# Twelve middle rounds of a five-engine pipeline: a register loop over pairs of rounds against the same rounds written out

## The chip, the core and the metric

The kernel runs on one core of a Trainium2 chip. A core has five engines with an instruction stream each: TensorE (PE: matmuls, with the loading of weights shown apart as PEld), VectorE (DVE), ScalarE (ACT), GpSimd (POOL) and SyncE (SP), which here only issues DMAs. The engines meet at semaphores. The metric is the device time of the whole program in microseconds, as the median of several executions; a smaller one is better. TensorE's clock has two levels, 1.2 and 2.4 GHz, and the trace shows which share of full speed was granted in any stretch (1.00 is 2.4 GHz, 0.50 is 1.2 GHz).

## What is computed

Sixteen sequences of 256 tokens, 256 wide, go through two layers. A layer is a cross attention on a context and a block with self attention and experts:

```python
x = x + _L0_xattn_ref(ctx_1024, ctx_1024, _layernorm(x, axis=-1), ...)
x = x + _L0_ffn_ref(_layernorm(x, axis=-1), ...)      # 32 heads of 8, then an expert by position
x = x + _L1_xattn_ref(_layernorm(x, axis=-1), ctx_1024, ...)
x = x + _L1_ffn_ref(_layernorm(x, axis=-1), ...)      # 16 heads of 16, then top-2 routed experts
```

All of it up to the router's logits is local to a sequence. Only the last part, the routed experts of the second layer, needs all tokens at once.

## The kernel before

`program` calls `layers`, which is everything up to the logits, and then `experts`, the routed part with loops of its own. Only `layers` matters here.

`layers` is a pipeline over the 16 sequences, in **rounds**. In round r the kernel works on several sequences at once: the linear parts of the first attention and of the first self attention of sequence r+1 and the last linear parts of sequence r-2 (`lin1`), the middle part of sequence r-1 (`lin2`), the 32 narrow heads of sequence r (`h0`) and the 16 wider heads of sequence r-2 (`h1`). Rounds run from -1 to 17, 19 in all. Rounds 2 to 14 have every part in them; rounds -1, 0, 1 and 15, 16, 17 lack some.

The order of the steps within a round is the string `ORDER` (line 115), the same for each engine. Each letter is a thread: S is scores, T the turning of maxima, E exponentials, V values, P is `lin2` and Q is `lin1`. `schedule` (line 118) makes each engine's threads for a round and steps through the string. All engines run the same string, and every hand-over between them is a semaphore wait on a value that depends on the round.

`schedule` emits rounds -1, 0 and 1 one by one, then rounds 2 to 13 as a hardware loop `fori` over r = 2, 4, ..., 12 whose body is two rounds, and then rounds 14 to 17 one by one. So the loop has six passes and five jumps back, at the ends of rounds 3, 5, 7, 9 and 11. In the body r is a register: wait values (`now`, line 38, computes one into a register) and a few addresses are computed on each engine at each pass. The two parities are needed since some buffers alternate (`X1`, `Y`, `X3`, `VA[8]`).

At the end of a round and at the start of the next, the following steps matter:

- The last letters of `ORDER` hold the last steps of P and Q: the products of `wD_wk`, `wD_wq` and `wD_wv` (line 576 with those names; keys, queries and values of the wider heads of sequence r-1) and those of `wB_wq` and `wB_wv`. DVE and ACT split keys and queries into parts, and SP writes the parts to DRAM (`put`, line 356) and reads them back in stacked form into `KS` and `QS` (`fetch`, line 362).
- The first steps of a round on PE are the transposes of `CXA` (line 569) and of the head outputs `OS` (line 700), and then the first `scores` product (line 625), which waits for `KS` and `QS` of the wider heads. It is these that SP fetched at the end of the round before.
- The first step of a round on DVE is `moments` of the new sequence (line 924, `bnA`).

Of the kernel before, what the change touches and what calls it, by code (L numbers as in the profile page):

```python
# [99 lines left out]
def idle(n):  # L100

    return iter([0] * n)
# [12 lines left out]
ORDER = "QQPSPPSPQTSPETSETPSVEPTSTEQVSETQSETPQSVPSETPSQESPSQVPTSPQSETPSPEPSQVETPEPVESQTPESPSQEVPETSQPQESPVEQTPSQVEPQETPSVEPTEPEQVEQV"  # L115


def schedule(fori, n, threads):

    def round_(r, par, b=True, p=True, a=True, d=True):
        running = threads(r, par, b, p, a, d)
        for name in ORDER:
            next(running[name])

    round_(-1, 1, b=False, p=False, d=False)
    round_(0, 0, p=False, d=False)
    round_(1, 1, d=False)
    with fori(2, n - 3, 2) as r:
        round_(r, 0)
        round_(r + 1, 1)
    round_(n - 2, 0)
    round_(n - 1, 1, a=False)
    round_(n, 0, b=False, a=False)
    round_(n + 1, 1, b=False, p=False, a=False)  # L140


def layers(nc, a, out, scratch, sem, ident, ones, cst, logits, bank):
    B, S, D = a["x"].shape
    NE, _, FD = a["L0_ffn_w1"].shape
    DC, FC = D // P, FD // P
    assert S == 2 * P and DC == 2 and FC == 8 and B % NE == 0 and B % 2 == 0
# [8 lines left out]
    with ExitStack() as stack:  # L156
# [158 lines left out]
        def _(sp):  # L315
# [99 lines left out]
            def lin2(b, par):  # L415
# [28 lines left out]
                    fetch(16, b, c)  # L444
                yield

            schedule(sp.Fori, B, lambda r, par, b, p, a_, d: {
                "S": idle(N_SCORE), "T": idle(N_TURN), "E": idle(N_EXP), "V": idle(N_VALUE),
                "P": lin2(r - 1, 1 - par) if p else idle(N_LIN2), "Q": lin1(r + 1, r - 2, par, a_, d)})
            sp.wait_ge(s_store, 16 + B * 32)  # L450
# [4 lines left out]
        def _(g):  # L455
# [68 lines left out]
            def lin2(b, par):  # L524
# [25 lines left out]
                yield  # L550
                yield from idle(3)

            schedule(g.Fori, B, lambda r, par, b, p, a_, d: {
                "S": idle(N_SCORE), "T": idle(N_TURN), "E": idle(N_EXP), "V": idle(N_VALUE),
                "P": lin2(r - 1, 1 - par) if p else idle(N_LIN2), "Q": lin1(r + 1, r - 2, par, a_, d)})

# [2 lines left out]
        def _(t):  # L559
# [232 lines left out]
            def lin2(b, par):  # L792
# [88 lines left out]
                product(6, zTP, wD["wv"]).then_inc(*E.tick("v"))  # L881
                yield

            schedule(t.Fori, B, threads)


        @block.vector
        def _(v):
# [262 lines left out]
                x.then_inc(*dve["D1"].tick("v"))  # L1151
                yield

            schedule(v.Fori, B, threads)


        @block.scalar
        def _(s_):
# [146 lines left out]
                    yield  # L1305
                yield

            schedule(s_.Fori, B, threads)


def experts(nc, a, out, scratch, sem, ident, ones, cst, logits, bank):
# [449 lines left out]
```

## Time and profile before

| | |
|---|---|
| median of 3 runs | 2341.23 us (2328.07 to 2344.63) |
| the profiled execution | 2332.09 us, span 2330.3 us |
| PE busy | 1990.7 us, 85% |
| DVE, ACT, POOL busy | 1356.4, 1049.8, 500.4 us |
| mean granted TensorE clock | 0.918 |

The span falls into the setup (to about 30 us), the rounds (to about 1805 us) and the routed experts (the rest). Full rounds take a little over 100 us each. A row of waits names who waited, for whom, the total in us, the number of times and the longest. A row of a timeline has the start, the duration, engine, line, operation, tiles and count, and in brackets the idle time of the engine just before it with what ended it; "issue" there means that the engine waited for nothing that the profile shows. A row of a table by stretches has start and end, length, busy time of PE, PEld, DVE, ACT and POOL with the number of instructions, the granted clock, the DMA engines' share and GB/s.

### The profile page before, as it was taken

The numbers are of one execution on the slowest core, as the hardware profiler recorded it, in microseconds if no ns is written. First come the engines' busy times: TensorE is split into PE (matmuls) and PEld (weight loads), VectorE is DVE, ScalarE is ACT, GpSimd is POOL, SyncE is SP. The second block draws the span as 40 slices with busy tenths as digits, with TensorE's granted clock in tenths as the row PEclk, the third lists the DMA queues.
The fourth block names the chain that finished last, engine by engine and source line by source line (L and its number), as shares of the span: only waits on it lengthen the run. The fifth ranks groups of instructions, "written<-read, shape, count | busy, mean of one in ns | idle before, by whom it ended". The sixth has DMA issues, their size and how long they took to land. (4 is left out here: it accounts for less than half of the span.)

```text
span 2330.3 us, 42953 instructions
## 1 busy us (share of the span) xinstructions
PE 1990.7 (85%) x13779; PEld 1480.5 (64%) x13779; DVE 1356.4 (58%) x3560; ACT 1049.8 (45%) x2004; POOL 500.4 (21%) x413
## 2 busy tenths in 40 slices
PE   5689999999999999999999999989865007999997
PEld 4456666676666667666666766666553007999996
DVE  2345666675666667566666756656523505676664
ACT  0244556465555646555564655556422003333332
POOL 1102121220212122121212212120120271322222
PEclk8689999999999999999999999999986558999998
DMA  5222352524335241433525243251211444434333
GB/s 164 73 72 77 106 167 69 156 67 136 96 104 162 75 155 67 136 97 103 163 73 155 67 136 100 90 161 66 87 35 63 158 134 125 87 78 120 78 83 71
DMA packets 223826, 245.30 MB, mean 105 GB/s; under 512 B 13098, under 2 KB 214763, under 8 KB 223616
## 3 DMA queue, kind: packets, MB, share of 16 engines
q1 hardware_dynamic: 211280, 226.58, 30.9%
q0 software_dynamic: 12336, 16.10, 4.0%
q8 instruction: 110, 1.80, 0.3%
q14 instruction: 100, 0.82, 0.1%
HBM read 158.24 MB, written 85.33 MB: 105 GB/s over the span
## 5 line engine op out<-in xcount | busy, mean ns | idle before, releaser
L957 DVE TENSOR_REDUCE MX<-bank 128x2 f32<-128x512 f32 x768 | 493.5, 684 | 267.0 <-PE bank L625 265.8
L1184 ACT ACTIVATE PT<-bank 128x512 f32<-128x512 f32 x768 | 416.7, 596 | 217.8 <-PE bank L662 215.2
L625 PE MATMUL bank<-KS,QS 32*128 32x256 f32 (+1 forms) x1536 | 206.5, 349 | 68.6 <-DMA QS<-q_dram 50.3
L625 PEld LDWEIGHTS bank<-KS,QS 32*128 32x128 f32 (+1 forms) x1536 | 123.6, 199 | 158.2 <-issue 80.4
L677 PE MATMUL bank<-PT,VA 128*32 128x256 f32 x3072 | 213.1, 396 | 11.7 <-ACT PT L1184 10.1
L662 PE MATMUL bank<-QM,KS 32*128 32x256 f32 (+1 forms) x1536 | 192.4, 328 | 12.3 <-ACT PT L1184 11.5
L1542 ACT ACTIVATE hid<-bank,b1T 128x512 f32<-128x512 f32 x128 | 87.9, 687 | 234.9 <-issue 188.8
L662 PEld LDWEIGHTS bank<-QM,KS 32*128 32x128 f32 (+1 forms) x1536 | 118.3, 189 | 110.4 <-issue 83.8
L1453 POOL DMA_INDIRECT out_dram<-yo,rows x64 | 107.1, 1674 | 290.8 <-DMA out_dram<-yo,rows 135.0
L477 POOL TENSOR_TENSOR rrB<-uwB,cst 128x4 f32<-128x4 f32 x16 | 16.3, 1017 | 610.2 <-DVE uwB L932 610.2
L1509 PE MATMUL bank<-W2h,hTh 128*128 128x256 f32 x512 | 145.4, 284 | 0.0
L1509 PE MATMUL bank<-W2h,hTl 128*128 128x256 f32 x512 | 144.1, 282 | 0.0
L1509 PE MATMUL bank<-W2l,hTh 128*128 128x256 f32 x512 | 143.9, 281 | 0.0
L677 PEld LDWEIGHTS bank<-PT,VA 128*32 128x32 f32 x3072 | 82.5, 111 | 92.6 <-issue 35.0
L1196 ACT ACTIVATE OS<-bank 128x256 f32<-128x256 f32 x192 | 73.8, 384 | 141.6 <-PE bank L677 141.3
L828 PE MATMUL bank<-W,HT 128*128 128x256 f32 x512 | 125.4, 388 | 0.0
L978 DVE TENSOR_TENSOR QM<-QS,bank 128x256 fp32r<-128x256 f32 x256 | 106.4, 416 | 32.5 <-PE bank L642 32.2
L576 PE MATMUL bank<-qTP,W 128*128 128x256 f32 x512 | 124.5, 386 | 0.0
L642 PE MATMUL bank<-cst,MT 128*128 128x128 f32 x512 | 111.5, 301 | 5.3 <-DVE QM L978 2.7
L1477 PE MATMUL bank<-cst,xg 128*128 128x128 f32 x136 | 18.5, 282 | 110.6 <-DMA xg<-slots_dram 110.6
L828 PEld LDWEIGHTS bank<-W,HT 128*128 128x128 f32 x512 | 92.3, 190 | 20.3 <-issue 6.2
L576 PEld LDWEIGHTS bank<-qTP,W 128*128 128x128 f32 x512 | 92.2, 190 | 18.6 <-issue 6.2
(277 smaller groups left out, 3890.2 us busy)
## 6 DMA issues: line engine op xcount, KB each, us to landing
W<-in_L_ffn_w_dram SPq DMA_DIRECT2D x54, 1024.0 KB, 7.4
KS<-k_dram SPq DMA_DIRECT2D x64, 512.0 KB, 5.3
QS<-q_dram SPq DMA_DIRECT2D x64, 512.0 KB, 5.8
xg<-slots_dram SPq DMA_DIRECT2D x18, 520.0 KB
slots_dram<-zeros SPq DMA_DIRECT2D x16, 520.0 KB, 4.0
k_dram<-qTQ SPq DMA_DIRECT2D x64, 128.0 KB, 2.4
q_dram<-pTQ SPq DMA_DIRECT2D x64, 128.0 KB, 5.4
k_dram<-PRP SPq DMA_DIRECT2D x64, 128.0 KB
```

The lines of the kernel that those rows point to most:

```text
L576: i = mm(halves(b)[:, o, :], lhsT[:, c, o * P:(o + 1) * P], rhs[:, c, :], start=c == 0, stop=last and c == 1)
L625: x = mm(halves(u)[:, r, :], Q[strip, slot, r * P:(r + 1) * P], K[strip, slot, :], start=True, stop=True)
L642: x = t.transpose(bank[4][:, D + r * P:D + (r + 1) * P], MT[h.width][:, slot % 2, r, :], ident)
L662: x = mm(halves(2 + u)[:, kc, :], K[strip, slot, kc * P:(kc + 1) * P], QM[strip, slot % 2, :], start=True, stop=True)
L677: x = mm(bank[4][SLOT * j:SLOT * (j + 1), 0:D], V[:, kc, n * per:n * per + SLOT], PT[:, n % 8, kc, :], start=kc == 0, stop=kc == 1, tile_p ...
L828: x = mm(halves(7)[:, r, :], HT[:, f, r * P:(r + 1) * P], W2[:, f, :], start=f == 0, stop=f == FC - 1)
L957: v.tensor_reduce(MX[:, slot % 2, j, :], halves(u), AX, ALU.max, negate=True).then_inc(h.maxed, 1)
L978: v.tensor_tensor(QM[:, slot % 2, :], QS[h.width][:, slot, :].bitcast(F32), bank[4][:, D:2 * D], ALU.add).then_inc(h.shifted, 1)
L1184: s_.activation(PT[:, n % 8, :, :], halves(2 + n % 2), ACT.Exp, scale=h.scale).then_inc(h.exp, 1)
L1453: g.indirect_dma_start(out=out, out_offset=bass.IndirectOffsetOnAxis(ap=rows_[j % 2][:, r:r + 1], axis=0), in_=yo[j % 2][:, r, :], in_offs ...
L1509: x = mm(bank[YB[r]][:, 0:D], hT[p][:, f, r * P:(r + 1) * P], W2S[i][q][:, f, :], start=(n, f) == (0, 0), stop=(n, f) == (len(TERMS) - 1, ...
L1542: s_.activation(hid[:, f % 4, :], bank[HB[f % 4]][:, :], ACT.Relu, bias=b1T[:, bass.ds(e, 1), f]).then_inc(s_hid, 1)
```

## The change

`schedule` no longer takes the engine's loop and goes over rounds 2 to 13 in Python, so the twelve rounds stand one behind the other in each engine's program. r is then a number: wait values and addresses become constants. The order of the steps, the waits, the buffers and the data moved are the same.

```diff
-def schedule(fori, n, threads):
+def schedule(n, threads):
...
-    with fori(2, n - 3, 2) as r:
+    for r in range(2, n - 3, 2):
         round_(r, 0)
         round_(r + 1, 1)
...
-            schedule(sp.Fori, B, lambda r, par, b, p, a_, d: {
+            schedule(B, lambda r, par, b, p, a_, d: {
...
-            schedule(t.Fori, B, threads)
+            schedule(B, threads)
```

The last line stands for the same edit on the four other engines. The instructions in the program show it in two places. Names in them are tiles; "x4" counts equal instructions in a row. First TensorE at the end of the loop's body, in the program before; the row behind the branch is round 14, the first after the loop:

```order
L662 MATMUL bank<-QM,KS 128x256 x4
L576 MATMUL bank<-wD_wv,nTP 128x256 x4
L662 MATMUL bank<-QM,KS 128x256 x4
L576 MATMUL bank<-nTQ,wB_wq 128x256 x4
L677 MATMUL bank<-PT,VA 32x256 x8
L662 MATMUL bank<-QM,KS 128x256 x4
L576 MATMUL bank<-wB_wv,nTQ 128x256 x4
L677 MATMUL bank<-PT,VA 32x256 x8
L134 REGISTER_ALU
L134 COMPARE_AND_BRANCH
L569 MATMUL bank<-cst,CXA 128x128 x4
```

The branch goes back to the body's head, which in the program before reads on TensorE:

```order
L709 ISA
L569 MATMUL bank<-cst,CXA 128x128 x4
L285 ISA
L795 REGISTER_ALU
L700 MATMUL bank<-cst,OS 128x128 x4
L40 ISA
L621 ISA
L625 MATMUL bank<-KS,QS 128x256 x4
L700 MATMUL bank<-cst,OS 128x128 x4
L285 REGISTER_ALU
```

The same place on TensorE in the changed program, at the step from round 3 to round 4:

```order
L576 MATMUL bank<-nTQ,wB_wq 128x256 x4
L677 MATMUL bank<-PT,VA 32x256 x8
L662 MATMUL bank<-QM,KS 128x256 x4
L576 MATMUL bank<-wB_wv,nTQ 128x256 x4
L677 MATMUL bank<-PT,VA 32x256 x8
L569 MATMUL bank<-cst,CXA 128x128 x4
L700 MATMUL bank<-cst,OS 128x128 x4
L625 MATMUL bank<-KS,QS 128x256 x4
```

The matmuls stand in the same order; the branch and the register instructions between them are gone. In the loop's body TensorE has 128 REGISTER_ALU and 32 ISA rows, VectorE 183 and 44, ScalarE 142 and 33, GpSimd 11 and 22, SyncE 21 and 34 (some of VectorE's are computing instructions). Second, SyncE at the end of the body before, where the fetches are issued:

```order
L356 DMA q_dram<-cTP 8x16x256 x4
L40 REGISTER_ALU
L356 DMA q_dram<-cxTP 8x16x256 x2
L40 REGISTER_ALU
L40 ISA
L362 DMA KS<-k_dram 128x4x256
L362 DMA QS<-q_dram 128x4x256
L362 DMA KS<-k_dram 128x4x256
L362 DMA QS<-q_dram 128x4x256
L40 REGISTER_ALU
L356 DMA q_dram<-pTQ 16x8x256 x4
```

In the changed program these DMAs follow each other in the same order, without the four rows of registers between them.

## Rows read from the trace of the kernel before

**Rows 1.** The page's busy line, and its two queues that carry instructions.

```profile
PE 1990.7 (85%) x13779; PEld 1480.5 (64%) x13779; DVE 1356.4 (58%) x3560; ACT 1049.8 (45%) x2004; POOL 500.4 (21%) x413
...
q8 instruction: 110, 1.80, 0.3%
q14 instruction: 100, 0.82, 0.1%
```

**Rows 2.** Busy time by stretch: all rounds of the loop, 2 to 13.

```profile
236.81:1458.16 1221.35, 1154.68 (x8450) 820.23 (x8449) 794.86 (x2160) 686.21 (x1357) 244.44 (x204) 0.97 0.36 114
```

**Rows 3.** What TensorE waited for in the same stretch, the three largest rows.

```profile
PE bank L625 <- DMA QS<-q_dram: 25.0, 9, 4.0
PE bank L569 <- issue: 19.4, 5, 4.4
PE bank L662 <- ACT PT L1184: 5.1, 12, 0.5
```

**Rows 4.** Timeline of TensorE where round 12 begins, behind a jump back.

```profile
1253.78 1.07 PE L677 MATMUL bank<-PT,VA 128*32 128x256 f32 x16
1258.27 0.65 PE L569 MATMUL bank<-cst,CXA 128*128 128x128 f32 x4 [3.42 <-issue]
1258.76 0.75 PE L700 MATMUL bank<-cst,OS 128*128 128x128 f32 x4
1259.72 0.80 PE L625 MATMUL bank<-KS,QS 64*128 64x256 f32 x4 [0.21 <-DMA QS<-q_dram]
```

**Rows 5.** Timeline of TensorE where round 13 begins, inside the body.

```profile
1356.11 1.07 PE L677 MATMUL bank<-PT,VA 128*32 128x256 f32 x16
1357.11 0.66 PE L569 MATMUL bank<-cst,CXA 128*128 128x128 f32 x4
1357.61 0.60 PE L700 MATMUL bank<-cst,OS 128*128 128x128 f32 x4
1361.33 0.69 PE L625 MATMUL bank<-KS,QS 64*128 64x256 f32 x4 [3.12 <-DMA QS<-q_dram]
```

**Rows 6.** By stretch: wD_wv product to next round's first score, over the five jumps back.

```profile
430.26:444.45 14.19, 10.28 (x74) 6.87 (x73) 4.73 (x15) 6.02 (x13) 2.31 (x3) 0.96 0.68 202
...
1246.10:1259.72 13.62, 9.99 (x75) 6.60 (x73) 4.56 (x15) 6.01 (x13) 1.03 (x1) 0.98 0.65 204
sum 71.63, PE 51.45 PEld 34.70 DVE 22.95 ACT 30.10 POOL 9.72; mean PE 10.29 PEld 6.94 DVE 4.59 ACT 6.02 POOL 1.94
```

**Rows 7.** The same over the eight steps without a jump, into rounds 2 to 14.

```profile
1348.43:1361.33 12.90, 9.78 (x74) 6.59 (x73) 5.08 (x16) 6.06 (x13) 3.51 (x3) 1.00 0.69 223
1448.98:1462.69 13.71, 9.78 (x74) 6.60 (x73) 5.08 (x16) 6.02 (x13) 3.51 (x3) 1.00 0.73 224
sum 106.49, PE 78.24 PEld 52.78 DVE 40.63 ACT 48.38 POOL 28.10; mean PE 9.78 PEld 6.60 DVE 5.08 ACT 6.05 POOL 3.51
```

**Rows 8.** By stretch: first score to wD_wv product, the five rounds behind a jump.

```profile
444.45:532.48 88.03, 85.42 (x633) 60.96 (x633) 61.50 (x166) 51.14 (x101) 18.07 (x15) 0.99 0.32 100
...
sum 441.63, PE 431.19 PEld 308.13 DVE 309.26 ACT 255.75 POOL 92.20; mean PE 86.24 PEld 61.63 DVE 61.85 ACT 51.15 POOL 18.44
```

**Rows 9.** The same for the loop's seven other rounds (last, sum), and for round 14.

```profile
1361.33:1448.98 87.65, 85.80 (x633) 61.16 (x633) 60.91 (x164) 51.13 (x101) 16.86 (x14) 0.98 0.31 99
sum 615.31, PE 603.59 PEld 431.21 DVE 427.09 ACT 357.94 POOL 118.04; mean PE 86.23 PEld 61.60 DVE 61.01 ACT 51.13 POOL 16.86
...
1462.69:1552.44 89.75, 88.40 (x632) 63.02 (x632) 61.26 (x164) 51.02 (x101) 18.05 (x15) 0.94 0.27 89
```

**Rows 10.** By stretch: slow-clock spells of rounds 13, 14; second halves of rounds 12 to 14.

```profile
1361.30:1364.70 3.40, 3.37 (x17) 2.59 (x18) 2.50 (x9) 0.00 (x0) 0.00 (x0) 0.53 1.01 311
1463.10:1473.30 10.20, 9.95 (x50) 7.29 (x49) 8.39 (x24) 3.16 (x6) 0.00 (x0) 0.54 0.95 316
1298.92:1348.43 49.51, 48.47 (x373) 34.68 (x369) 34.83 (x99) 27.34 (x58) 16.86 (x14) 1.00 0.29 91
1399.71:1448.98 49.27, 48.47 (x373) 34.69 (x369) 34.67 (x99) 27.34 (x58) 16.86 (x14) 1.00 0.29 91
1503.12:1552.44 49.32, 48.39 (x372) 34.69 (x368) 34.72 (x99) 27.17 (x58) 18.05 (x15) 1.00 0.29 92
```

**Rows 11.** Timeline of SyncE: the first QS fetch ahead of round 12, and ahead of round 15.

```profile
1255.23 0.37 SPq L362 DMA_DIRECT2D QS<-q_dram  x1
...
1561.46 0.37 SPq L362 DMA_DIRECT2D QS<-q_dram  x1
```

**Rows 12.** Timeline of VectorE where round 12 begins.

```profile
1256.45 0.75 DVE L924 BATCH_NORM_STATS2 bnA<-X 128x6 f32<-128x256 f32 x2 [4.65 <-issue]
```

**Rows 13.** Timeline of TensorE: the first scores of rounds 14 and 15.

```profile
1462.69 0.50 PE L625 MATMUL bank<-KS,QS 64*128 64x256 f32 x4 [3.93 <-DMA QS<-q_dram]
...
1566.27 0.80 PE L625 MATMUL bank<-KS,QS 64*128 64x256 f32 x4 [4.48 <-DMA QS<-q_dram]
```

More of the change, by code:

```diff
@@ L551, in lin2 @@
                 yield from idle(3)
-            schedule(g.Fori, B, lambda r, par, b, p, a_, d: {
+            schedule(B, lambda r, par, b, p, a_, d: {
                 "S": idle(N_SCORE), "T": idle(N_TURN), "E": idle(N_EXP), "V": idle(N_VALUE),
@@ L1152, in lin2 @@
                 yield
-            schedule(v.Fori, B, threads)
+            schedule(B, threads)
         @block.scalar
@@ L1306, in lin2 @@
                 yield
-            schedule(s_.Fori, B, threads)
+            schedule(B, threads)
 def experts(nc, a, out, scratch, sem, ident, ones, cst, logits, bank):
```

## The prediction

> **What bounds the kernel now.** I read the page first. TensorE is busy 85% of the span, VectorE 58% [rows 1], and the rounds are tighter than that: over the loop's twelve rounds TensorE is busy 1154.68 of 1221.35 us [rows 2]. What the loop costs can only lie in the 66.67 us that are left, or in work that runs slower than it must. Next, the waits of TensorE over the same stretch [rows 3]. Two rows stand out: 25.0 us in 9 waits for the DMA that fills `QS`, and 19.4 us in 5 waits "issue", ahead of the `CXA` transposes. Together 44.4 us, and 22.3 us are left for all else (66.67 - 44.4), the largest of it 5.1 us in 12 waits for ScalarE.
>
> Five is the number of jumps back. The timeline of TensorE shows the place. Round 12 begins behind a jump: the last matmuls of round 11 start at 1253.78, then 3.42 us of nothing, then `CXA` at 1258.27, `OS`, and the first score at 1259.72 after 0.21 us of waiting [rows 4]. Round 13 begins inside the body, without a jump: `CXA` and `OS` follow at once, and then the first score waits 3.12 us for `QS` [rows 5]. The two sequences have the same matmuls. VectorE shows the same hole of 4.65 us behind the jump [rows 12].
>
> So the engine stops 3.4 to 4.4 us for code at a jump, and 3.1 to 4.0 us for data where there is no jump. The Trainium skill's page "Runtime: NRT & Kernel Launch", section "Instruction fetch mechanics", says that a taken branch to code outside the two blocks held makes the engine wait for a fetch from memory. The trace agrees, with 19.4 us over five jumps.
>
> **What the change removes.** (1) The jumps. The tempting sum is 5 x 3.9 = 19.4 us [rows 3]. (The same section of the Trainium skill's "Runtime: NRT & Kernel Launch" advises full unrolling for this reason; by it the whole of the stall would be won.) The rows speak against the 19.4, because what is late next is already visible: the stacked `QS`. SyncE issues its first half at 1255.23, ahead of round 12 [rows 11], and the score starts at 1259.72 [rows 4], some 4.5 us later. TensorE, without the hole, would be there at about 1256.1 (1259.72 - 0.21 - 3.42) and wait. I measure this from the `wD_wv` product, near the end of a round, to the first score of the next: over the five jumps 71.63 us, 14.33 each [rows 6]; over the eight steps without one 106.49 us, 13.31 each [rows 7]. A jump costs 1.02 us here, five of them **5.1 us**. The other 3 us of each hole are covered by the fetch of `QS`.
>
> (2) What a jump leaves behind it. VectorE starts its round late and has the first norm still to do. From the first score to the `wD_wv` product, the five rounds behind a jump take 441.63 / 5 = 88.33 us [rows 8], the other seven of the loop 615.31 / 7 = 87.90 [rows 9]. Five times 0.43 is **2.2 us**.
>
> (3) Register instructions. Per pass of the body TensorE loses 160 rows of registers, ScalarE 175 and VectorE some 200. They run in the engine's own instruction stream, so they can only cost where the engine is not behind a queue of work. Round 14 is the test that the trace before already holds: it is a full round, written out. Its second half, from the experts' second product to `wD_wv`, takes 49.32 us, where round 12's takes 49.51 and round 13's 49.27 [rows 10]. I take 0.19 us for each of the six even rounds, **1.1 us**, and nothing for the odd ones. From both sides: nothing, or all of the 22.3 us of other idle time.
>
> (4) SyncE. Its wait values become constants, which could bring `QS` earlier. Ahead of round 15, whose fetch was issued by written-out code, `QS` goes out 9.02 us after `wD_wv` (1561.46 - 1552.44); ahead of round 12, in the loop, 9.13 (1255.23 - 1246.10) [rows 6, 9, 11]. It waits for the parts to land in DRAM, not for SyncE's instructions. I take nothing. Round 15 even waits 4.48 us [rows 13], since it lacks `CXA`.
>
> (5) Nothing is added but code. The queues that carry instructions moved 1.80 and 0.82 MB in 0.4% of the DMA engines' time [rows 1], so even twice that is no load. POOL has 500.4 us of work and is never waited for long; its part counts nothing.
>
> The sum is 5.1 + 2.2 + 1.1 = 8.4 us. The profiled execution took 2332.09 us, which gives 2323.7. That execution is 9.1 us faster than the median of the three, 2341.23; against the median the same sum gives **2333 us**, 0.36% less.
>
> **The rivals.**
>
> *The holes come back in full.* If the code's absence let the stack land earlier, up to 19.4 us is won, and if `QS` were no longer waited for, 44.4 us (2322 to 2297). For it: SyncE and ScalarE have fewer instructions ahead of the fetch. Against it: the 9.02 against 9.13 us above. 12%.
>
> *Registers were the hidden brake.* If the other idle time of 22.3 us went too, 2341 - 8 - 22 = 2311. Against it: the half of round 14. 5%.
>
> *The clock eats it (slower).* Behind each gap at a round's start TensorE runs at 1.2 GHz for a while: 3.4 us at the start of round 13, but 10.2 us in round 14, the one written-out full round, at a granted clock of about 0.5 [rows 10]. That round takes 89.75 us from score to `wD_wv`, where the loop's twelve took (441.63 + 615.31) / 12 = 88.08 [rows 8, 9]. If written-out rounds always did this, twelve times 1.67 is 20 us more, and with the 5.1 us won at the boundaries the kernel takes 2356 us. The point that decides is the length of the slow-clock spell. I hold it for chance: the gap ahead of round 14 (3.93 us [rows 13], with 4.0 the longest of the nine before it [rows 3]) is no longer than others that were followed by short spells, and the second half of round 14 is quick. 15%.
>
> *Straight code is not fetched in time (slower).* A hole like those at the jumps, once per round and inside it, where no `QS` hides it: 12 x 3.9 = 47 us, less 8.4, gives 2380. Against it: rounds 14 to 17 are straight code, and TensorE's wait ahead of rounds 13 and 15 is for data, not "issue" [rows 5, 13]. The chance is 5%. (The same section of the Trainium skill's "Runtime: NRT & Kernel Launch" says that stepping into the next block in sequence is mostly hidden; by that rule too there is no such hole. No run here shows the block's size.)
>
> *The hole is not the jump's.* Then it stays, and the time is 2341. Against it: five holes at five jumps, none at the eight other steps [rows 3, 7]. 3%.
>
> **How the numbers follow.** The forecast has 60%. Its own range is what the bounds give: at least nothing (rounds 13 and 14 together, without a jump, take 12.90 + 87.65 + 13.71 + 89.75 = 204.0 us [rows 7, 9], an average pair with one (71.63 + 441.63) / 5 + (106.49 / 8 + 87.90) = 203.9 [rows 6 to 9]), at most some 12 (the 8.4 with the 0.43 and the 0.19 for every round), and the spread of the runs shown, 8 us each way: 2321 to 2347. With the lower end of "in full" and the milder half of the clock rival, 2316 to 2350 leaves less than 2 in 10 outside. One per cent, about what a measurement of this kernel can tell from no change, is 23 us. Faster by more needs the larger part of the first rival or the second: 8%. Slower by more needs the fetch rival, or the clock and bad luck: 5%. The rest, 87%, is no difference.
>
> **What would show it.** In the profile of the changed kernel: no "issue" wait ahead of `CXA` at line 569; in its place twelve waits for `QS` at round starts instead of nine, 3 to 4 us each, some 42 us in all instead of 25.0 (seven of the nine are full ones at 3.5 on average); 13.3 us from `wD_wv` to the first score in every round; about 87.9 us from there to `wD_wv`; slow-clock spells of the same mixed lengths; register time not visible. I am wrong if the `QS` waits are clearly shorter than 3 us (then the first rival), if the spells are all near 10 us (the clock), or if "issue" waits of microseconds turn up inside rounds (the fetch).

## The result

| | before | after |
|---|---|---|
| median | 2334.31 us (18 runs, 2323.95 to 2344.63) | 2328.00 us (18 runs, 2319.76 to 2337.62) |
| ratio | | 0.9963, 95% interval 0.9949 to 0.9976 |
| span of the profiled execution | 2330.3 us | 2327.1 us |

The written-out kernel is faster by 0.37%, between 0.24 and 0.51%; that is 8.6 us, between 5.6 and 11.9. (The ratio is worked out from the single executions; the two medians lie 6.3 us apart.) The forecast was 0.36% less. The time came out, and so did the kind of change (no difference of more than 1%). The sum behind it did not hold term by term, and the experiments show at which terms it failed.

The page of the kernel after: its head, and the two queues that carry instructions.

```profile
span 2327.1 us, 39251 instructions
PE 1993.7 (86%) x13779; PEld 1483.4 (64%) x13779; DVE 1355.8 (58%) x3560; ACT 1046.9 (45%) x2004; POOL 499.8 (21%) x413
...
q8 instruction: 97, 1.59, 0.3%
q14 instruction: 71, 0.58, 0.1%
```

The engines did the same work as in [rows 1]. The instruction queues moved less than before, 97 packets for 110 and 71 for 100. Fewer packets would fit a loop body that is fetched again at its passes; the page does not say which code a packet brought.

What TensorE waited for in the after kernel, rounds 2 to 13 (who waited, for whom, us in all, times, longest):

```profile
PE bank L625 <- DMA QS<-q_dram: 38.9, 12, 3.8
PE bank L662 <- ACT PT L1184: 5.2, 12, 0.5
PE bank L576 <- ACT nTP L1165: 4.2, 12, 0.4
```

Against [rows 3]: the 19.4 us of "issue" are gone, and the waits for `QS` have grown from 25.0 us in 9 to 38.9 in 12. Of 44.4 us of idle time at the starts of rounds 38.9 are left. The timeline of the after kernel where round 12 begins, as in [rows 4]:

```profile
1245.45 1.07 PE L677 MATMUL bank<-PT,VA 128*32 128x256 f32 x16
1246.45 0.66 PE L569 MATMUL bank<-cst,CXA 128*128 128x128 f32 x4
1246.94 0.60 PE L700 MATMUL bank<-cst,OS 128*128 128x128 f32 x4
1250.40 0.50 PE L625 MATMUL bank<-KS,QS 64*128 64x256 f32 x4 [2.85 <-DMA QS<-q_dram]
```

It now looks like the start of round 13 in [rows 5]: `CXA` and `OS` at once, and then the wait for data. By the two stretches of the prediction, in the after kernel: first the sum of the twelve steps from the `wD_wv` product to the first score (into rounds 2 to 13), then the twelve insides of rounds, of which round 7 is shown.

```profile
sum 156.28, PE 117.39 PEld 79.24 DVE 60.95 ACT 72.13 POOL 42.14; mean PE 9.78 PEld 6.60 DVE 5.08 ACT 6.01 POOL 3.51
```

```profile
743.38:833.65 90.27, 88.39 (x632) 62.86 (x632) 61.17 (x164) 50.98 (x101) 16.82 (x14) 0.95 0.31 95
...
sum 1056.62, PE 1034.53 PEld 739.76 DVE 732.74 ACT 611.04 POOL 201.85; mean PE 86.21 PEld 61.65 DVE 61.06 ACT 50.92 POOL 16.82
```

Before, the twelve steps took 164.41 us (71.63 + 106.49 less the 13.71 into round 14 [rows 6, 7]) and the insides 1056.94 (441.63 + 615.31 [rows 8, 9]). So in these two profiles the steps gave 8.13 us and the insides 0.32, where 5.1 and 3.3 (2.2 and 1.1) had been forecast. The two whole spans differ by 3.2 us only (2330.3 and 2327.1): outside the twelve rounds, where nothing was changed, the profile of the changed kernel is 5 us longer. How much of that is the kernel and how much the execution is the first thing the experiments had to tell.

### The profile page after: what moved, and what is told of

Read it like the earlier page. It is cut to its first block and busy times, and to the rows that moved or that the text cites. A ratio compares the mean times of both kernels' runs of the same rounds, so it can differ in the third digit from the quotient of the medians.

```text
span 2327.1 us, 39251 instructions
## 1 busy us (share of the span) xinstructions
PE 1993.7 (86%) x13779; PEld 1483.4 (64%) x13779; DVE 1355.8 (58%) x3560; ACT 1046.9 (45%) x2004; POOL 499.8 (21%) x413
## 5 line engine op out<-in xcount | busy, mean ns | idle before, releaser
L1542 ACT ACTIVATE hid<-bank,b1T 128x512 f32<-128x512 f32 x128 | 87.9, 687 | 235.1 <-issue 152.8
```

## The experiments

In the following "step" is the stretch from the `wD_wv` product to the first score of the next round, and "jump places" are the five steps at which the kernel before jumps back (ends of rounds 3, 5, 7, 9, 11). The table has the mean step in us from each profile. Three of the five jump places have a jump in three_loops, none has one in the changed kernel and in one_pass. The ratio is to the kernel before as measured beside each.

| kernel | ratio to before (95%) | jump places | seven others |
|---|---|---|---|
| before | 1 | 14.33 | 13.25 |
| changed | 0.9963 (0.9949 to 0.9976) | 12.83 | 13.16 |
| changed, a second profile | one time, 2330.38 us | 13.33 | 13.34 |
| one_pass | 0.9968 (0.9956 to 0.9980) | 13.23 | 13.14 |
| three_loops | 1.0015 (0.9997 to 1.0033) | 14.22 | 13.13 |
| pe_straight | 1.0007 (0.9992 to 1.0022) | 13.98 | 13.44 |
| pe_loop | 0.9985 (0.9969 to 1.0002) | 14.13 | 13.41 |
| sp_loop | 0.9993 (0.9977 to 1.0009) | 13.75 | 13.88 |
| pe_sp_straight | 1.0003 (0.9980 to 1.0026) | 13.87 | 12.75 |

### The same kernel again

The changed kernel, unedited, for a second profile.

> The changed kernel once more, for a second profile. Expected if the reading holds: twelve waits for QS between 2.6 and 4 us, 13.0 us from wD_wv to the first score on average within 0.2 us, no issue wait ahead of CXA, and slow-clock spells of 3.4 or 6.8 us in another mixture.

Its waits for `QS`, the sum of its twelve steps, and two insides with the sum of all twelve:

```profile
PE bank L625 <- DMA QS<-q_dram: 42.7, 12, 4.4
```

```profile
sum 160.04, PE 117.39 PEld 79.17 DVE 60.93 ACT 72.16 POOL 42.19; mean PE 9.78 PEld 6.60 DVE 5.08 ACT 6.01 POOL 3.52
```

```profile
1151.40:1241.27 89.87, 88.33 (x633) 63.10 (x633) 61.27 (x164) 51.06 (x101) 16.84 (x14) 0.94 0.30 95
...
1357.19:1444.78 87.59, 85.70 (x632) 61.28 (x632) 61.07 (x164) 50.94 (x101) 16.88 (x14) 0.98 0.31 98
sum 1063.34, PE 1042.89 PEld 745.57 DVE 733.62 ACT 611.82 POOL 202.18; mean PE 86.91 PEld 62.13 DVE 61.13 ACT 50.98 POOL 16.85
```

Twelve waits and no hole came as expected. The sizes did not: two of the waits are longer than 4 us (4.14 and 4.40), the mean step of 13.34 us lies outside "13.0 within 0.2", and three of the slow-clock spells are 10.2 us long. The insides are 6.7 us longer than in the first profile, and steps and insides together 10.5 us (1223.38 against 1212.90). That is more than the change itself brings, and it makes the twelve rounds of this execution 2 us longer than those of the kernel before (1221.35). So the agreement of 8.45 us in one pair of profiles with a forecast of 8.4 proves nothing; the ratio of many runs carries the result, and profiles are read here for places and kinds of waits. The difference of the insides is the clock: the round with 89.87 us was granted 0.94, that with 87.59 us 0.98.

### One loop with no jump taken

```diff
-    with fori(2, n - 3, 2) as r:
-        round_(r, 0)
-        round_(r + 1, 1)
+    for first_ in range(2, n - 3, 2):
+        with fori(first_, first_ + 1, 2) as r:
+            round_(r, 0)
+            round_(r + 1, 1)
```

> Six loops of one pass each: no jump back is ever taken, but every pair of rounds begins and ends with branch instructions that go to the code right behind them; the wait values are constants. Theory: as the changed kernel, 8 us less than before, no hole. Rival (every branch instruction makes a hole): about the time of before, with the holes there.

Ratio 0.9968, as the changed kernel, and twelve waits for `QS` (40.8 us in all) with no hole. Branch instructions that go on to the code right behind them cost nothing that can be seen here, and leave no hole; the program has 90 instructions more than the changed one, 39341 for 39251.

### Three loops of two passes

```diff
-    with fori(2, n - 3, 2) as r:
-        round_(r, 0)
-        round_(r + 1, 1)
+    for first_ in range(2, n - 3, 4):
+        with fori(first_, first_ + 3, 2) as r:
+            round_(r, 0)
+            round_(r + 1, 1)
```

> The middle rounds as three loops of two passes each: three jumps back instead of five, and the registers all stay. Theory (a jump costs TensorE what its hole exceeds the wait for QS by, about 1.6 us with what it leaves behind): two holes fewer, 2 x 1.6 = 3 us less than before, no hole where a loop ends and the next begins, a QS wait there instead. Rival (the gain comes from the register instructions, which make SyncE and VectorE late): no gain, since they all stay, and the boundary without a jump stays at 13.3 us from wD_wv to the first score. Rival (every branch instruction makes a hole): holes at all five ends of rounds 3, 5, 7, 9, 11, as before.

TensorE's waits in rounds 2 to 13 of this kernel:

```profile
PE bank L626 <- DMA QS<-q_dram: 33.1, 11, 4.4
PE bank L570 <- issue: 11.5, 3, 4.3
```

Three holes at three jumps, as the theory said, and none where a loop ends. But no time was won: 1.0015 where 0.9987 was expected, and the interval leaves that out. At the two places that no longer jump the wait for `QS` was 4.33 and 4.37 us, and the steps were 14.11 and 14.15 us, hardly shorter than the mean of 14.27 at the three that do. Taking two jumps away, with the registers left in place, won nothing. That was the first sign that the step of 13.3 us was not there to be had by removing jumps alone.

### TensorE alone, and all but TensorE

`schedule` gets `None` for the loop on the engines that are written out, and goes over the rounds in Python then. pe_straight:

```diff
-            schedule(t.Fori, B, threads)
+            schedule(None, B, threads)
```

> Only TensorE's rounds are written out; the four other engines keep the loop. Theory: TensorE's own hole goes, and the first score is then bound by QS; VectorE still starts its round some 4.7 us late, but what it does there (the norm) is needed later. The five boundaries come to 13.3 us instead of 14.3, and part of what follows stays late: 5 to 6 us less than before in all. Rival (the holes of all engines are equal partners): about a fifth of the gain, 2 us.

pe_loop has that edit on the four other engines instead, and not on TensorE:

> Only TensorE keeps the loop; the four others are written out. Theory: TensorE's holes of 3.4 to 4.4 us stay, the five boundaries stay at 14.0 to 14.3 us; 1 to 3 us less than before from what VectorE and SyncE no longer bring late. Rival (registers on SyncE and VectorE): most of the 8 us, as these are gone here.

TensorE's waits, first with TensorE alone written out, then with it alone in a loop:

```profile
PE bank L630 <- DMA QS<-q_dram: 46.6, 12, 4.8
```

```profile
PE bank L630 <- DMA QS<-q_dram: 25.4, 7, 5.2
PE bank L574 <- issue: 18.9, 5, 4.3
```

With TensorE written out its holes are gone, and the kernel wins nothing (1.0007; 5 to 6 us were expected). The waits for `QS` have grown to 46.6 us, more than the 44.4 us of holes and waits before. At the jump places the step is 13.98 us: `QS` itself comes that late there, and TensorE's hole of 14.33 was only a little later. The other way round, with all but TensorE written out, the holes stay and the step is 14.13; 0.9985 is 3.5 us, a little over the 1 to 3 us expected for it, and its interval reaches from 7 us to no change. Two limits of nearly the same length lie side by side at the five places, one on TensorE and one on the way of `QS`. Each alone holds the step up. The expectation for pe_straight took the one for the other's slack.

### What makes QS late

sp_loop leaves only SyncE in the loop; pe_sp_straight writes out TensorE and SyncE and leaves the three others in it.

> Only SyncE keeps the loop; the four computing engines are written out. The runs so far: written out TensorE alone gained nothing, since QS came late at the steps where the four others jump (13.98 us from wD_wv to the first score, 12.83 with all written out). Theory A (the code fetches of the jumping engines are in the way of the QS transfer): with four engines not jumping the step comes to about 13.3 us at the five places, as at those without a jump, and the kernel wins some 5 us. Theory B (SyncE's register instructions send the parts out 0.4 us later, and that is all): 13.5 to 14.0 at all twelve steps, and 1 to 3 us are won.

> TensorE and SyncE are written out, VectorE, ScalarE and GpSimd jump. Theory A (fetches in the way): the five steps behind a jump stay at 13.5 to 14, longer than the seven others at about 13.1; at most 3 us are won. Theory B (SyncE's registers): all twelve steps at about 13.0, as in the changed kernel, and 6 to 8 us are won.

SyncE's timeline ahead of round 12. First where SyncE loops (pe_straight; its `wD_wv` product starts at 1246.84), then where it is written out (the changed kernel; 1237.76):

```profile
1248.93 2.42 SPq L361 DMA_DIRECT2D q_dram<-cTP  x4
...
1255.84 0.37 SPq L367 DMA_DIRECT2D QS<-q_dram  x1
```

```profile
1239.46 2.47 SPq L356 DMA_DIRECT2D q_dram<-cTP  x4
...
1246.51 0.36 SPq L362 DMA_DIRECT2D QS<-q_dram  x1
```

The query parts go out 2.09 us after the product in the one and 1.70 in the other, `QS` 9.00 and 8.75. The 2.09 is met at nearly every step of every kernel in which SyncE loops, the 1.70 at nearly every one in which it is written out, at jump places and elsewhere alike. So it goes with the register instructions that SyncE has ahead of its waits, and not with the jump. The mean step over all twelve, TensorE written out in each: 13.67 and 13.83 with SyncE in the loop, 13.02, 13.34, 13.18 (one_pass) and 13.22 (pe_sp_straight) without. That is 13.75 against 13.19, 0.56 us a step or 6.7 us in twelve. The later parts explain only some of it: over the same steps `QS` itself goes out at 9.08 and at 8.86 us after the product, 0.22 apart, and in sp_loop, with the longest steps, it goes out at 8.90, as in the second profile of the changed kernel (8.88). What is left passes between the issue of `QS` and the score, and these runs do not tell why. The sums of the twelve steps, sp_loop first:

```profile
sum 165.91, PE 117.40 PEld 79.18 DVE 60.94 ACT 72.16 POOL 42.20; mean PE 9.78 PEld 6.60 DVE 5.08 ACT 6.01 POOL 3.52
```

and in pe_sp_straight, the five jump places (the longest, and the sum) and then the seven others:

```profile
834.36:849.71 15.35, 9.78 (x75) 6.60 (x73) 5.08 (x16) 6.03 (x13) 2.03 (x2) 0.92 0.65 202
...
sum 69.37, PE 48.90 PEld 32.97 DVE 23.86 ACT 30.02 POOL 7.36; mean PE 9.78 PEld 6.59 DVE 4.77 ACT 6.00 POOL 1.47
```

```profile
sum 89.24, PE 68.47 PEld 46.18 DVE 35.53 ACT 42.42 POOL 24.62; mean PE 9.78 PEld 6.60 DVE 5.08 ACT 6.06 POOL 3.52
```

So for the steps theory B fits sp_loop, and theory A fits pe_sp_straight: where three engines jump the step is 13.87 us, and 12.75 at the seven others, while the two profiles of the changed kernel have no such difference (12.83 and 13.33 against 13.16 and 13.34). In the stretch between the first `KS` and the first score there are, in pe_sp_straight, two to four packets of code at jump places and none or one elsewhere, beside the transfer of `QS`; in the kernel before they are four and none. With five places in one profile, and one of them at 15.35, the size of this part (0.5 to 1 us) is not settled.

The times say the same as the steps. sp_loop measures 0.9993, a gain of 1.6 us with an interval from 5.4 us won to 2 lost; theory B had 1 to 3 us, and theory A's 5 or so lies at the edge. pe_sp_straight measures 1.0003, where theory A had at most 3 us and theory B 6 to 8, which its interval leaves out. So SyncE's loop, left alone, takes back nearly all of the gain (0.9993 against 0.9963, some 7 us), and yet writing out SyncE and TensorE together wins none of it. pe_sp_straight has short steps (158.61 us in all, 5.8 less than before), and lost it inside the rounds, 1069.70 us against 1056.94. Its profile shows long spells at 1.2 GHz, as here at the start of round 6 (14 us at a granted clock of 0.52):

```profile
642.00:656.00 14.00, 13.12 (x58) 9.23 (x60) 9.51 (x27) 3.37 (x6) 1.29 (x2) 0.52 0.72 243
```

Counted by the microsecond over rounds 2 to 13 TensorE spent some 65 us at the lower level in the profile before, 58 and 81 in the two of the changed kernel, and 95 here. With two profiles of one kernel over 20 us apart this can be chance in a profile. That its median shows no gain either, over 12 runs, stays open.

### The wait of QS for its parts taken away

SyncE writes the parts of the wider heads, keys and queries, for sequence 0 only; later fetches of `KS` and `QS` are still issued but wait for no new parts, so the wider heads of the later sequences are computed from those of sequence 0. The cut shows the queries' half of the edit; the keys' is the same, and VectorE's wait for the writes is taken out with it. In the loop kernel and in the written-out one:

```diff
-                made(act, "D1", b, "qh")
-                put(16, "q", False)
-                made(dve, "D1", b, "ql")
-                put(16, "q", True)
+                if first(b):
+                    made(act, "D1", b, "qh")
+                    put(16, "q", False)
+                    made(dve, "D1", b, "ql")
+                    put(16, "q", True)
...
-                    ready(s_parts[width, w, c], b * PARTED + PARTED)
+                    ready(s_parts[width, w, c], PARTED if width == 16 else b * PARTED + PARTED)
```

> The loop stays, but the parts of keys and queries of the wider heads are written to DRAM for sequence 0 only, so later sequences read sequence 0's and QS no longer comes late (96 x 128 KB less DMA per part kind; the attention of the wider heads is then computed on wrong keys and queries, with the same instructions on the compute engines). Theory: the waits for QS at round starts go, at jumps there is nothing to take them over from, so the holes of 3.4 to 4.4 us stay in full. The kernel loses the QS waits of the seven non-jump rounds, some 25 us, and more where slow-clock spells go too. Rival (the hole isn't covered by QS, only absorbed later by slack): no larger difference between loop and straight code than before.

> The same cut on the written-out kernel. Theory: with no QS wait the jumps' holes are bare in the loop version, so straight beats loop here by 5 x 3.9 = 19 us or more instead of 8, since the slow-clock spells behind the gaps go as well. Rival: straight beats loop by 8 us, as in the uncut pair.

Medians of 2281.99 us (ratio 0.9772, 0.9748 to 0.9795) and 2258.48 us (0.9677, 0.9659 to 0.9695), of five executions each. The distance between loop and straight code is 23.5 us here, 1.0% of the kernel before, where it is 0.4% with the fetch in place. TensorE's waits in cut_loop, and its timeline where round 12 begins, behind the last jump:

```profile
PE bank L571 <- issue: 16.8, 5, 3.6
...
PE bank L627 <- DMA QS<-q_dram: 3.6, 1, 3.6
```

```profile
1225.77 1.07 PE L679 MATMUL bank<-PT,VA 128*32 128x256 f32 x16
1230.16 1.11 PE L571 MATMUL bank<-cst,CXA 128*128 128x128 f32 x4 [3.33 <-issue]
1231.07 1.06 PE L702 MATMUL bank<-cst,OS 128*128 128x128 f32 x4
1232.06 0.79 PE L627 MATMUL bank<-KS,QS 64*128 64x256 f32 x4
```

The holes now lie bare. The five jump places of cut_loop and of cut_straight, sums:

```profile
sum 67.50, PE 50.71 PEld 34.30 DVE 23.13 ACT 29.51 POOL 14.35; mean PE 10.14 PEld 6.86 DVE 4.63 ACT 5.90 POOL 2.87
```

```profile
sum 48.58, PE 48.58 PEld 32.99 DVE 22.66 ACT 28.80 POOL 8.31; mean PE 9.72 PEld 6.60 DVE 4.53 ACT 5.76 POOL 1.66
```

A jump costs 3.8 us there (13.50 against 9.72), and TensorE is busy 48.58 of 48.58 us in the straight one. This settles the chief reason of the prediction: it is the wait for `QS` that hides what a jump costs. The expectation was 19 us or more, and the rival's 8 us is out. The rounds behind a jump, from the first score to the `wD_wv` product, sums of five, cut_loop first:

```profile
sum 439.94, PE 428.42 PEld 305.69 DVE 308.22 ACT 256.33 POOL 87.61; mean PE 85.68 PEld 61.14 DVE 61.64 ACT 51.27 POOL 17.52
```

```profile
sum 437.86, PE 422.00 PEld 300.08 DVE 307.46 ACT 256.05 POOL 93.60; mean PE 84.40 PEld 60.02 DVE 61.49 ACT 51.21 POOL 18.72
```

That is 439.94 against 437.86 us, 0.42 us a round, half of it in the first half of the round and half in the second.

### QS sent out earlier

If the time to `QS` sets the steps, one can try to shorten it. First by order: the three query parts of half 0 before those of half 1, once in the loop kernel and once in the written-out one.

```diff
-                put(16, "q", False)
                 made(dve, "D1", b, "ql")
-                put(16, "q", True)
+                for c in range(DC):
+                    for part_ in range(PARTS):
+                        dst, src = part_rows(16, "q", part_, c)
+                        sp.dma_start(dst, src).then_inc(s_parts[16, "q", c], 16)
```

> The loop stays; SyncE writes the query parts of the wider heads half by half (the three parts of half 0, then those of half 1), so that the first QS fetch can go out about 1.5 us earlier. Nothing is left out. Theory: only the seven rounds that do not begin behind a jump gain, about 1.5 us each, 10 us; at jumps the hole is now longer than the fetch and is the bound, no gain. Rival (QS is not what the first score waits for, the DMA rings are simply full): no gain.

> The same on the written-out kernel, nothing left out. Theory: all rounds gain about 1.5 us, so 12 x 1.5 = 18 us below the changed kernel, and the distance between loop and straight grows from 8 to about 16 us. Rival: no gain, distance stays 8 us.

Ratios 1.0024 (1.0010 to 1.0038) and 0.9970 (0.9956 to 0.9984): the loop kernel is slower, the straight one gains nothing over the changed kernel. SyncE's timeline in half_first_straight, ahead of round 12 (`wD_wv` at 1247.23), and where the first score starts:

```profile
1254.20 0.37 SPq L362 DMA_DIRECT2D QS<-q_dram  x1
```

```profile
1260.02 0.80 PE L627 MATMUL bank<-KS,QS 64*128 64x256 f32 x4 [3.00 <-DMA QS<-q_dram]
```

`QS` goes out 6.97 us after the product for 8.75 before, and the score starts at 12.79 instead of 12.64: 1.8 us earlier out, not earlier in. From issue to score it takes 5.8 us for 3.9. The DMA engines are busy there. In the changed kernel, the four microseconds ahead of that score:

```profile
1246.00:1248.00 2.00, 1.54 (x20) 0.89 (x12) 1.08 (x4) 1.26 (x3) 1.16 (x1) 1.00 0.76 262
1248.00:1250.00 2.00, 0.00 (x0) 0.00 (x0) 0.16 (x1) 0.00 (x0) 1.32 (x2) 1.00 0.86 296
```

Over all twelve steps it is the same: `QS` goes out at 7.05 us, and the step is 13.27. The rival stated with the expectation, full DMA engines, is what this looks like; the runs do not tell it from another limit of the transfer. In the loop version the holes grew as well, from 19.4 us in five to:

```profile
PE bank L571 <- issue: 26.3, 5, 5.6
```

The `QS` fetch now goes out before TensorE's hole begins (ahead of round 12 at 1253.56, the hole at 1255.04), and the DMA engines are busy 98% and more of the time in each of these five holes, where in the kernel before it was 72 to 95%. The five steps rose from 14.33 to 15.88 us with it.

Then by another issuer: in the written-out kernel ScalarE itself issues the four writes of the query heads right after making them, and SyncE no longer does.

```diff
-                made(act, "D1", b, "qh")
-                put(16, "q", False)
                 made(dve, "D1", b, "ql")
                 put(16, "q", True)
...
                     x.then_inc(*act["D1"].tick(n + "h"))
+                    if n == "q":
+                        if not first(b):
+                            for c in range(DC):
+                                s_.wait_ge(s_stack[16, c], b * STACKED)
+                        wait(s_, act, "D1", b, "qh")
+                        for part_ in range(PARTS):
+                            if not PART_RESTS["q"][part_]:
+                                for c in range(DC):
+                                    to, src = part_rows(16, "q", part_, c)
+                                    s_.dma_start(to, src).then_inc(s_parts[16, "q", c], 16)
```

> The written-out kernel, nothing left out; ScalarE itself issues the four writes of the query heads of the wider heads right after it made them, and SyncE only the two rests, so that the last part is written about 2.5 us earlier. Theory (the chain from the last product to QS sets the first score, by the time its parts land): the steps fall from 13.0 to 11 us or less, 20 us less than the changed kernel. Rival (the DMA engines are the limit there, as the run with halves first suggests, where QS went out 1.9 us earlier and landed no earlier): no gain, or a loss from ScalarE's 2.5 us of issuing.

Median 2348.91 us, ratio 1.0084 (1.0061 to 1.0107). ScalarE's timeline, and TensorE's largest wait in rounds 2 to 13:

```profile
1254.93 4.00 ACTq L1312 DMA_DIRECT2D q_dram<-cTP  x4
1259.03 1.08 ACT L1182 ACTIVATE PT<-bank 128x512 f32<-128x512 f32 x2 [4.21 <-issue]
```

```profile
PE bank L660 <- ACT PT L1182: 45.9, 23, 4.0
```

Four issues keep ScalarE for 4.00 us, where SyncE takes 2.4 for four. The exponential behind them is late by that, TensorE waits for it before the round's end, and by the time it reaches the first score `QS` is there. The wait has only changed its place, and it is longer: the steps are 15.5 us in the mean, where 11 or less had been expected. Of the runs that compute everything none beat the changed kernel.

## Why the prediction was right

**The bound, and the holes.** Right. Five holes at five jumps, none after (and none in one_pass, whose branches go straight on). "No issue wait ahead of `CXA`, twelve waits for `QS`" is what the profile shows, with 38.9 and 42.7 us in two profiles where some 42 had been forecast.

**(1) The jumps, 5.1 us.** The mechanism is right and shown: where no wait for `QS` follows the jumps cost 3.8 us each at the step, with it a fraction. What failed is the step "over the eight steps without one 13.31 each", taken as what the jump places would fall to once TensorE no longer jumps. With TensorE alone written out they fell to 13.98 only, and the kernel won nothing. `QS` was late there for reasons of its own. They fell to 12.83, 13.33 and 13.23 when nothing jumped on any engine, and not when only SyncE was written out with TensorE (13.87).

**(4) SyncE, nothing.** This term was mis-sized. With SyncE alone in the loop the kernel is 0.9993 of before, with nothing in it 0.9963: 0.30%, some 7 us, with intervals that just do not meet. The argument for nothing was that `QS` goes out at 9.02 us from written-out code and at 9.13 from the loop. That was one step against one step, where the twelve steps of the old trace spread from 8.4 to 9.8. The row that shows the registers was in the same trace one link earlier: the query parts go out 2.09 us after the product ahead of round 12 and 1.72 us ahead of round 15. How those 0.4 us become 7 is not shown. The steps with TensorE written out differ by 0.56 us each, 6.7 us in all, but `QS` goes out only 0.22 us later, and the seven places that never jump are as short in kernels where all loops stay (13.25 before, 13.13 in three_loops) as in the changed one (13.16, 13.34). SyncE's rows in the kernel before, ahead of round 12 and ahead of round 15:

```profile
1248.19 2.42 SPq L356 DMA_DIRECT2D q_dram<-cTP  x4
...
1554.16 2.64 SPq L356 DMA_DIRECT2D q_dram<-cTP  x4
```

**(2) What a jump leaves behind, 2.2 us.** Counted in part twice, and not shown for this kernel. The rounds behind a jump are all even ones, and 0.21 of their 0.43 us lies in the second half of the round, which is the register time of term (3). So 0.2 us a jump is left for this term, 1 us in five. The pair without the wait for `QS` shows that much: 0.42 us a round behind a jump, half of it in the first half. In the full kernel it is lost in the clock: the insides of the rounds took 1056.94 us before and 1056.62 and 1063.34 after.

**(3) Registers, 1.1 us.** Right in size and place, and it is not TensorE's own. The second half of an even round, 49.51 us in [rows 10], takes 49.3 in the changed kernel, 49.25 with TensorE alone in the loop, and 49.6 with TensorE and SyncE alone written out. So it comes from the loop of the three engines behind, VectorE, ScalarE and GpSimd. The kernel did not keep the 1.4 us or so that this is worth in six rounds: round 7 took 1.9 us back (last section).

**The sum.** 8.4 us, measured 8.6 (5.6 to 11.9). (4) was low by some 7 us, and (1), as far as it is TensorE's jump, high by all its 5.1: that jump taken away alone won nothing (1.0007, at best 0.9992). That errors of this size cancelled is luck. Nor is the gain a sum of terms by engine, as the forecast took it to be: four kernels that write out one, two or four of the five engines win nothing clear of noise, and why only all five together do stays open. What was sound is the bound: the old trace showed that of the 19.4 us of holes most would come back as waits for `QS`. The 2333 us themselves stood on a median of three executions, 2341.23, where eighteen give 2334.31; the changed kernel's 2328.00 lies 5 us below them.

**The rivals.** The holes did not come back in full (38.9 us of 44.4 remain), the other idle time did not go, and written-out code did not stall TensorE: its largest "issue" wait inside the changed rounds is 0.2 us. VectorE has one of 0.35 us (last section). The clock rival was judged rightly as chance. Behind the gaps spells of 3.4 and 6.8 us dominate again, single ones reach 10.2 in the second profile, and they differ between two executions of one kernel more than between loop and straight code. But they are also why rounds inside vary by up to 3 us, which the prediction had no term for.

## What to carry over

When a stall is removed, ask what else arrives at that moment, and by how much it would be late without the stall; if two things are late by the same length, changing one of them gives nothing, however clean its row looks. Compare such stretches as means over many places, not one against one, and let runs, not one pair of profiles, carry a difference of half a per cent. A register loop costs its jump back only where the engine has no other wait to hide it. And an engine for which a term of nothing is taken needs a run of its own: leaving only SyncE in the loop, which was taken as free, gave back nearly the whole gain.

## What the runs showed of the hardware

- A jump back stops TensorE, and its hole is the longer the busier the DMA engines are in it: 3.1 to 3.7 us at a DMA share of 0.54 to 0.70 (cut_loop, 16.8 us in five), 3.4 to 4.4 at 0.72 to 0.95 (before, 19.4), 4.8 to 5.6 at 0.98 and more (half_first_loop, 26.3). The Trainium skill's page "Runtime: NRT & Kernel Launch", section "Instruction fetch mechanics", says that a taken branch out of the two pages held waits for a DMA fetch of its target. The traces agree, with five holes at five jumps and a length that goes with the DMA share.
- TensorE's spells at 1.2 GHz hang on the gaps. In act_puts, whose long waits lie before the round's end, the spells lie there too, and the first halves of all its rounds are granted 1.00. In cut_straight, whose steps have no gap from round 3 on, the insides of its rounds from round 3 on were granted 1.00 and took 87.5 to 87.9 us, where the changed kernel's take 87.4 to 90.3. Round 12 of cut_straight:

```profile
1212.78:1300.30 87.52, 84.40 (x634) 60.02 (x633) 61.49 (x166) 51.22 (x102) 18.71 (x16) 1.00 0.27 83
```

- A spell can also follow a very short gap. In the changed kernel one lies inside round 7, at 821 us, and makes its second half 1.9 us longer (51.17 for 49.3); the second profile of the kernel has it at the same place (51.22), and so have half_first_straight and act_puts (51.2). Just ahead of it VectorE stops for 0.35 us for nothing that the profile shows, and TensorE waits 0.34 us for it:

```profile
818.42 0.88 DVE L1132 SCALAR_TENSOR_TENSOR X<-bank,stC,XBP 128x256 f32<-128x256 f32 x2 [0.35 <-issue]
...
820.84 0.80 PE L569 MATMUL bank<-cst,NQ 128*128 128x128 f32 x4 [0.34 <-DVE logits L1061]
...
821.00:824.00 3.00, 3.00 (x24) 1.34 (x23) 2.04 (x5) 1.40 (x3) 2.82 (x3) 0.54 0.07 22
```

  VectorE's stop stands in the same round of every kernel in which VectorE has no loop instruction at all, pe_loop, sp_loop and cut_straight too; in these three no spell follows, and the second half is longer by 0.35 us only. So it is a small cost of the written-out code on VectorE; what it waits for is not shown.
